# Routed experts' up-projections and products one slot sooner, embedding of the next chunk one slot sooner

### What is the reference?

```python
h = conv16x16(lsq_quant(x, alpha_a), lsq_quant(W, alpha_w)) + b    # 64 images x 64 tokens, D=192
# mixer on layernorm(h)
x_in, z = split(x @ in_w.T + in_b)
xc = silu(conv3(x_in) + conv_b)
delta = softplus(xc @ delta_w.T + delta_b); B = xc @ B_w.T; C = xc @ C_w.T   # N=16 states
state = exp(delta * A) * state + delta * B * xc                    # scan over the tokens
y = (sum_n(state * C) + xc * D_param) * silu(z)
h = h + y @ out_w.T + out_b
# feed-forward on layernorm(h): 8 routed experts (top 2 groups of 4, then top 2) and a shared one
cw = weights of the two chosen experts, 0 for the others           # tokens x 8
h = h + sum_e cw[:, e] * (silu(x @ w1[e].T) * (x @ w3[e].T)) @ w2[e].T + shared(x)
```

### Which lines change?

Experts 1 to 8 have their up-projections (TensorE, with the tanh on ScalarE) in slots 10 to 17 rather than 11 to 18, and their products (VectorE) in slots 11 to 18 rather than 12 to 19. The weighing on GpSimd gets a list of its own, WEIGH, and stays in slots 12 to 19; the down-projections stay in 14 to 21. Turning the routing weights stays in slot 11. The two halves of the embedding of chunk i+2, its evacuation and the first norm (statistics, inverse deviation, application, low part) go one slot sooner.

```diff
-UP = [10] + list(range(12, 12 + E))
-PE_UP = [9] + list(range(11, 11 + E))
-DOWN = [u + 2 for u in UP]
+UP = [10] + list(range(11, 11 + E))
+PE_UP = [9] + list(range(10, 10 + E))
+WEIGH = [u + 1 for u in UP]
+DOWN = [12] + [u + 3 for u in UP[1:]]
...
-             turn_cw=11, embed=(19, 20))
+             turn_cw=11, embed=(18, 19))
...
-              exp=20, ln=20, norm_apply1=22)
+              exp=20, ln=20, norm_apply1=21)
...
-              route_experts=9, bc_rest=7, route_weights=10, bc_parts=9, steps=22, embed_out=21, stats1=21,
+              route_experts=9, bc_rest=7, route_weights=10, bc_parts=9, steps=22, embed_out=20, stats1=20,
...
-POOL_AT = dict(inv_std2=4, norm_low2=5, with_out_b=9, inv_std1=21, norm_low1=22)
+POOL_AT = dict(inv_std2=4, norm_low2=5, with_out_b=9, inv_std1=20, norm_low1=21)
...
                 for k in range(1, EX):
-                    if post and slot == UP[k]:
+                    if post and slot == WEIGH[k]:
                         expert_weigh(i - 1, k)
```

### What does the profiler show before the change?

One profiled execution on the slowest core, in us unless ns is written; L12 is line 12 of the kernel. 1 busy time (PEld: TensorE's weight loads), 2 busy tenths in 40 slices (PEclk: granted clock), 3 DMA queues, 4 the chain that ended last, 5 costly groups with the idle time before them and its releaser, 6 DMA issues.

```text
span 768.3 us, 9795 instructions
## 1 busy us (share of the span) xinstructions
PE 592.7 (77%) x3058; PEld 336.7 (44%) x3058; DVE 612.6 (80%) x976; ACT 474.5 (62%) x725; POOL 583.6 (76%) x494
## 2 busy tenths in 40 slices
PE   2444544968997799779977999689977985899497
PEld 2212212524653366326642575246533652366255
DVE  6868587788898898888898889888889888785142
ACT  3367788687577757776678666875774374332321
POOL 0107799698978898789969897989888988996122
PEclk9655566989998999889998999899989997699589
DMA  8323334223632461336332444234324332430021
GB/s 328 143 72 101 122 93 150 97 90 118 200 103 89 140 218 63 93 106 229 104 104 90 160 161 141 71 118 137 104 89 132 129 118 84 138 129 31 0 84 48
DMA packets 43043, 90.80 MB, mean 118 GB/s; under 512 B 5584, under 2 KB 28496, under 8 KB 41840
## 3 DMA queue, kind: packets, MB, share of 16 engines
q1 hardware_dynamic: 42992, 90.18, 35.4%
HBM read 85.57 MB, written 3.54 MB: 116 GB/s over the span
## 4 chain that ended last, share of the span: by engine, by line
POOL 39%; issue 21%; PE 19%; DVE 11%; ACT 7%; DMA 1%; SPq 1%; POOLq 1%; DVEq 0%; ACTq 0%
POOL hc L1644 21%; POOL ya L1652 7%; POOL work L1663 6%; PE pf L550 4%; POOL xl L1623 3%; PE pf L792 3%; PE pg L550 2%; DVE hs L1299 2%; PE pf L726 2%; PE pf L724 2%; PE pg L679 2%; PE pf L711 2%; POOL h0b L1630 1%; DVE stats L1214 1%; DVE xc L1241 1%
## 5 line engine op out<-in xcount | busy, mean ns | idle before, releaser
L1299 DVE TENSOR_TENSOR_SCAN hs<-decay,pb 128x512 f32<-128x512 f32 x192 | 234.4, 1221 | 38.1 <-ACT decay L1020 7.5
L1644 POOL TENSOR_TENSOR hc<-hs,cg 128x512 f32<-128x512 f32 x168 | 219.0, 1304 | 34.5 <-DVE hs L1299 34.4
L1652 POOL TENSOR_TENSOR ya<-ya,hc 128x512 f32<-128x512 f32 x144 | 183.7, 1275 | 11.3
L792 PE MATMUL pf<-w,work 128*128 128x192 f32 x576 | 106.2, 328 | 2.2 <-POOL work L1663 2.2
L1663 POOL TENSOR_TENSOR work<-work,cwg 128x512 f32<-128x512 f32 x64 | 81.5, 1274 | 31.3 <-DVE work L1376 31.3
L792 PEld LDWEIGHTS pf<-w,work 128*128 128x128 f32 x576 | 96.5, 190 | 11.1 <-POOL work L1663 3.4
L1291 DVE TENSOR_TENSOR pb<-pb,ut 128x512 f32<-128x512 f32 x128 | 87.8, 686 | 14.1 <-PE pb L666 13.9
L1020 ACT ACTIVATE decay<-dt,a_neg 128x504 f32<-128x504 f32 x128 | 89.9, 705 | 3.3 <-DVE hs L1299 2.4
L550 PE MATMUL pf<-x_parts,w_hi 128*128 128x512 f16 x240 | 76.2, 433 | 9.5 <-DVE work L1376 5.8
L666 PE MATMUL pb<-bc,sel 96*128 96x512 bf16 x128 | 54.3, 426 | 35.5 <-DVE hs L1299 32.0
L1060 ACT ACTIVATE work<-pf,half_unscale 128x512 f32<-128x512 f32 x40 | 27.5, 687 | 75.8 <-PE pf L550 75.3
(11 more groups left out here) (216 smaller groups left out, 1174.2 us busy)
## 6 DMA issues: line engine op xcount, KB each, us to landing
cg<-c_home SPq DMA_DIRECT2D x64, 512.0 KB, 3.6
cg<-c_home SPq DMA_DIRECT2D x128, 128.0 KB, 3.9
cwg<-cw_home SPq DMA_DIRECT2D x32, 512.0 KB, 4.1
xs<-in_x_dram SPq DMA_DIRECT2D x7, 1536.0 KB, 6.4
out_dram<-h SPq DMA_DIRECT2D x8, 384.0 KB, 2.6
work<-in_w_dram SPq DMA_DIRECT2D x2, 1152.0 KB, 11.4
xs<-in_x_dram SPq DMA_DIRECT2D x2, 768.0 KB, 6.1
w<-in_w_dram SPq DMA_DIRECT2D x1, 864.0 KB, 14.2
```

What stands on the lines that cost most here:

```text
L792: last = mm(tok_tile(2, tt), eh[k % EH_RING][:, tt * P:(tt + 1) * P], w2[:, e, :], start=False, stop=(k == EX - 1), skip_group_check=True)
L1299: v.tensor_tensor_scan(hs[u % H_RING], decay[u % A_RING], b[:], 0.0, ALU.mult, ALU.add).then_inc(s_h_ready, 1)
L1644: g.tensor_tensor(dst, hs[u % H_RING], cg[slot][:, j, :], ALU.mult).then_inc(s_hc_ready, 1)
L1652: g.tensor_tensor(ya[:, j, :], ya[:, j, :], hc[j], ALU.add).then_inc(s_y_added, 1)
```

### What were the times without the change?

| engine | busy us | share |
|---|---|---|
| TensorE | 592.7 | 77% |
| VectorE | 612.6 | 80% |
| ScalarE | 474.5 | 62% |
| GpSimd | 583.6 | 76% |

### What was predicted before the run?

The prediction took GpSimd to bound a body of 82.0 us. It added 3.3 us in each of 7 bodies with experts, 23 us, and about 1 us in the first body: 770 + 24 = 794 us, range 780 to 802.

### What happened to the run time?

Run time went up by 7.0%.

The changed kernel took 823.9 us (median) against 770.0 us before: the ratio is 1.070, with a 95% interval of 1.068 to 1.072, so 54 us slower where 24 us slower was forecast, and outside the range of 780 to 802. The profiled execution took 819.8 us with a span of 817.9 us, 49.6 us more than the span before. One of the five executions of the changed kernel stood apart, at 1891.0 us with a granted clock of 1.00; the ratio and its interval go by the other four, 819.8 to 824.1 us. GpSimd was busy for 581.9 us (583.6 before), VectorE for 612.3 us (612.6 before). The rest of the added time is waiting.

What follows compares the result with a forecast made beforehand.

Steps and rivals of the forecast that it cites:

- GpSimd bounds the body: Slots 12 to 20: GpSimd runs C product, sum and weighing back to back, bounding a body of 82.0 us.
- earlier products take nothing off its queue: Slots 12 to 20 on GpSimd: no weighing waits, so products a slot sooner than the weighing remove nothing.
- given back: After the first weighing: TensorE and GpSimd are both nearly full, so none of the 3 to 4 us is recovered.
- The stall in the expert zone: Slots 10 to 12: TensorE waits for expert 0's product; 3 to 4 us, say 3.3, in each of 7 bodies, 23 us.
- the spread of unit 12 on TensorE: Slots 10 to 12: it moves to about 345.2, behind expert 1's up-projection; GpSimd then stands 2 us idle.
- the product of expert 1 on VectorE: Now ahead of unit 12, whose scan ends at about 348.0, where GpSimd took it at 346.0.
- The step that failed: Body's end: wait kept; inverse deviation, one C product, 1.62 us for the high part, low part in the same order.
- 1 us for this half of the change: First body only: the embedding now waits for its input, about 1 us.

### Why the direction was right and the time wrong

**The cause.** The change made the kernel 54 us slower (823.9 us against 770.0 us). It lets work that must wait be issued ahead of work that others need, in queues that run strictly in order, at two places. With expert 1 alone put back behind unit 12, and the low part of the first norm put back behind the C product of unit 22, everything else staying a slot early, the kernel took 777.4 us, against 768.6 us for the kernel before measured beside it. So these two places make 45 of the 54 us.

**GpSimd bounds the body, and nothing is won.** The forecast said that GpSimd sets the pace and that earlier products take nothing off its queue. This held. In the profile before, GpSimd has no wait in front of any weighing of the middle bodies, so products that come sooner save it nothing. Its busy time hardly moved (583.6 to 581.9 us). Nothing of what was lost was given back: behind the first weighing it again runs from instruction to instruction.

**The stall in the expert zone.** The mechanism was right as far as it went: expert 1's up-projection waits on TensorE for expert 0's product and holds up the turning of the routing weights, which then come late from DRAM. It was sized at 3 to 4 us a body. In the body read most closely, GpSimd waited 2.61 us for the scan of unit 12 and 2.10 us for the weights, 4.7 us together; over the seven bodies the sum of the two was 3.8 to 5.0 us. With the experts' part alone the kernel took 797.1 us, 28.8 us more than before, or 4.1 us for each of 7 bodies, where the forecast had 23 us. One reason is the clock: in the changed kernel TensorE idles 4.76 us ahead of the up-projection, which then ran at a granted clock of 0.50: 4.24 us from its start to the spread behind it, where the trace before had 3.73 us at 0.59. The turning of the weights, at the same low clock, took 1.06 us instead of 0.61 us.

**Why unit 12 is late.** The forecast named the spread of unit 12 on TensorE and added the product of expert 1 on VectorE. It overlooked ScalarE, where expert 1's tanh now stands ahead of the decays of unit 12. The scan needs all three, and in the changed kernel they ended within 0.4 us of each other. There VectorE's order still came last, by 0.7 us; once the others are put right, ScalarE holds the scan just as long. With the routing weights turned and unit 12 spread ahead of the up-projection the kernel took 799.5 us, and in the execution that was profiled (805.6 us) GpSimd still waited 1.87 to 2.62 us for the scan in most bodies. With the product put behind as well the wait was 1.94 us in most bodies, and the kernel took 810.0 us. When the tanh was put behind too, that wait was gone in all bodies and the kernel took 792.5 us, though unit 13 then waited about 2 us in three of seven. So here the early up-projection reached the scan through three queues, and the wait at unit 12 went only when all three were undone. The tanh put back without the product was not tried.

**The step that failed.** The forecast said that the end of the body keeps its wait, as the inverse deviation, one C product, the wait for the high part and the low part "stand in the same order". Their order among themselves stayed, and the wait for the high part too (1.61 us). But the C product between them is another one, that of unit 21 instead of unit 22. The low part now stands ahead of the product of unit 22, where it stood behind it, and TensorE adds up the products of units 21 and 22 in slot 23 before anything else. So TensorE waited 4.12 us where it had waited 0.86 us, the spread and transposes of the next chunk queued behind it, and GpSimd waited 5.14 us instead of 1.36 us for the sums it needs before it can begin. Putting only that low part back to slot 22 gave 795.7 us, 27.4 us above the kernel before instead of 53.9 us, so 26.5 us less. Moving embedding and norm alone cost 16.3 us. The forecast had 1 us for this half of the change.

**What the two halves do together.** Alone they cost 28.8 and 16.3 us, 45 us in sum; together 54 us. The further 9 us are not explained in full. The executions that were profiled are 49.8, 28.9 and 15.3 us above the kernel before, so 5.6 us are left over between them. The waits of the expert zone are no part of it: 30.2 us in sum after the whole change, 30.0 us with the experts alone. GpSimd's waits at the six body ends are: 31.2 us in sum after the whole change, 26.8 us with embedding and norm alone, where two of the six were only 3.51 us long. That is 4.4 us of the 5.6. About 1 us of it comes from one body end of the changed kernel, where the clock stayed low beyond the sums and GpSimd waited 6.02 us; why it stays low longer there was not tried.

### What carries over to other kernels?

When a slot table moves work, go through each in-order queue and write down, for every instruction that moves, what it now stands in front of and who on another engine needs that; the same relative order within the moved group says nothing. An instruction that waits for a value made in the same slot belongs behind everything that is ready. Where an instruction needs inputs from three engines, undoing one or two of the orders may show little, or even look worse, until all three are undone.

### What did the runs show of the hardware that was not expected?

A wait on TensorE could cost its length and then the clock behind it. At two body ends of the kernel in which only embedding and first norm stand a slot sooner, the same four sums took 1.98 us at a granted clock of 1.00 and 3.43 us after the clock had fallen, and the length of the idle time right ahead did not decide it: 3.33 us ahead of the sums at full clock, 2.70 us ahead of the others. The two levels are 2.4 and 1.2 GHz. The Trainium skill, "TensorE: Matmul & The Clock Gate", section "HAM oscillation — how this bites in real kernels", describes a kernel whose matmul groups start slow behind a recurring wait for DMA, every time. The sums that took 3.43 us agree; the body end that kept the full clock behind 3.33 us shows that here, where the wait is for GpSimd, it is not every time. In the changed kernel five of the six long waits of GpSimd at a body's end were 4.92 to 5.14 us and one 6.02 us, against 3.51 us in the other kernel where the clock held.
